# Weight pieces, input and landing buffers reordered in the opening steps of an attention block, and one remainder of the graph block moved from GpSimd to VectorE

### Which function is being tuned?

```python
# block 0: L0 (x is 128 x 64 x 384)
q, k, v = (split_heads(x @ w + b) for w, b in ((wq, bq), (wk, bk), (wv, bv)))
attn = softmax(q @ k.T * dh**-0.5 + adj)
x1 = rmsnorm(x + (attn @ v) @ wo + bo, alpha1, gamma1)
ff = silu(x1 @ w1 + b1) @ w2 + b2
x = layernorm(x + rmsnorm(x1 + ff, alpha2, gamma2))
# block 1: L1, two layers on h, starting from h = x
a = softmax(h @ h.T / sqrt(D)); delta = a * adj; attn = delta / (sum(delta) + 1e-10)
ctx = (attn * upper) @ (h @ wl.T + bl) + diag(attn) * (h @ ws.T + bs) + (attn * lower) @ (h @ wr.T + br)
h = relu(layernorm_affine(ctx))
out = layernorm(x + h)
```

### Which lines change?

In the attention block the input of step 0 is loaded, rounded and subtracted after the first two weight pieces instead of after six. TensorE no longer waits for all six pieces at the start: the queries wait for two, the keys for three, the values for five, the output product of body 1 for six. The twelve later pieces land in six buffers: the four of before and two cut out of the tanh, half and gate tiles, which are now one tensor, so that the six W1 pieces are loaded without a wait and only the W2 pieces wait for a buffer. In body 0 the VectorE and ScalarE order is rewritten: the softmax of both tiles comes with only two pieces' remainders ahead of it, three more come behind it, ahead of the heads' remainder, and the input's remainder of step 1 comes after the heads'. The last six pieces' remainders go into body 1, where VectorE makes one after each half of the output sum, one ahead of `left_x1T`, and one each in turns 2, 7 and 8 of the hidden loop; the hidden chunks wait for the W1 pieces, and each second chunk of the down product for its W2 piece. GpSimd's `start_res2` of body 1 waits for all 18 pieces. The x tiles of step 0 are loaded ahead of the later pieces.

In the graph block the remainder of layer one's input (`hT_lo[0]`) is made by VectorE straight from PSUM, in place of GpSimd from the copy in SBUF; it stands behind the context moments of layer one. The transposes of layer two, which write the same banks, now wait for that remainder where they waited for ScalarE's rounding. Some semaphores are merged, and three are shared by both blocks; these lines, and others that only pass arguments, are left out here.

```diff
@@ -70,7 +70,7 @@
-PIECES_FIRST, PIECES_LATE = W1 // 2, FC
+PIECES_ALL, PIECES_FIRST, PIECES_UP = WROWS // 2, W1 // 2, W2 // 2
...
@@ -164,9 +164,10 @@
-        tanh = sb("tanh", [P, 2, STEP])
-        half = sb("half", [P, 2, STEP])
-        gate = sb("gate", [P, 2, STEP])
+        ffn = sb("ffn", [P, 3, 2, STEP])
+        tanh, half, gate = (ffn[:, n, :, :] for n in range(3))
+        ffn0, ffn1 = (ffn[:, :, :, :].rearrange("p a b n -> p (a b n)")[:, n * 2 * D:(n + 1) * 2 * D]
+                      .rearrange("p (r d) -> p r d", d=D) for n in range(2))
...
@@ -180,19 +181,19 @@
-        late_stage = [b[:, :, :].rearrange("p t d -> p (t d)") for b in (res2, x_gamma, normed, squares)]
-        late = len(late_stage)
+        big = [b[:, :, :] for b in (squares, res2, x_gamma, normed)]
+        landing = dict(zip(range(PIECES_FIRST, PIECES_ALL),
+                           (big[0], ffn0, ffn1, *big[1:], ffn0, ffn1, *big[1:], big[1])))
 
         def piece(n):
 
-            landed = scratch[:, n * 2 * D:(n + 1) * 2 * D] if n < PIECES_FIRST else late_stage[(n - PIECES_FIRST) % late]
-            return landed.rearrange("p (r d) -> p r d", d=D)
-
-        first_in = [sem(f"first_in{n}") for n in range(PIECES_FIRST)]
-        late_in = [sem(f"late_in{n}") for n in range(late)]
+            if n < PIECES_FIRST:
+                return scratch[:, n * 2 * D:(n + 1) * 2 * D].rearrange("p (r d) -> p r d", d=D)
+            return landing[n]
+
+        piece_in = [sem(f"piece_in{n}") for n in range(PIECES_ALL)]
         const_in, row_in, consts = sem("const_in"), sem("row_in"), sem("consts")
         w_rounded, w_left = sem("w_rounded"), sem("w_left")
-        passed_pe, passed_dve, passed_pool = sem("passed_pe"), sem("passed_dve"), sem("passed_pool")
         x_loaded = sig("x_loaded", 1, 16)
         xT_loaded = sig("xT_loaded", 1, 16)
         near_loaded = sig("near_loaded", 1, 16)
...
@@ -277,33 +282,34 @@
-            for n in range(PIECES_FIRST):
-                sp.dma_start(piece(n), weights[:, n * 2 * D:(n + 1) * 2 * D]).then_inc(first_in[n], 16)
-            sp.wait_ge(consts, 3)
+            def load_pieces(first, end):
+                for n in range(first, end):
+                    if n >= PIECES_UP:
+                        sp.wait_ge(w_left, {12: 8, 13: 9, 14: 10, 15: 11, 16: 12, 17: 15}[n])
+                    sp.dma_start(piece(n), weights[:, n * 2 * D:(n + 1) * 2 * D].rearrange("p (r d) -> p r d", d=D))\
+                        .then_inc(piece_in[n], 16)
+
+            load_pieces(0, 2)
             load_xT(0)
-
-            def load_late(m):
-                n = PIECES_FIRST + m
-                if m >= late:
-                    sp.wait_ge(w_left, n - late + 1)
-                sp.dma_start(piece(n), weights[:, n * 2 * D:(n + 1) * 2 * D]).then_inc(late_in[m % late], 16)
+            load_pieces(2, PIECES_FIRST)
+            sp.dma_start(row[:, :, :], rows).then_inc(row_in, 16)
 
             def body(i, a, f, e, n):
                 if a is not None:
                     load_near(a)
                 if n is not None:
                     load_xT(n)
+                if f is not None and e is None:
+                    load_pieces(PIECES_ALL - 1, PIECES_ALL)
+                if a is not None and f is None:
+                    load_x(a)
                 if f is None and a is not None:
-                    sp.dma_start(row[:, :, :], rows).then_inc(row_in, 16)
-                    for m in range(late):
-                        load_late(m)
+                    load_pieces(PIECES_FIRST, PIECES_UP)
                 if a is not None:
                     for t in range(TILES):
                         swap_values(a, t)
-                    sp.wait_ge(x_gamma_done.sem, x_gamma_done.upto(a - 1))
-                    sp.wait_ge(consts, 3)
-                    sp.dma_start(x_in[:, :, :], x.rearrange("(s t p) d -> s p t d", t=TILES, p=P)[a])\
-                        .then_inc(x_loaded.sem, 16)
+                if a is not None and f is not None:
+                    load_x(a)
                 if e is not None:
                     sp.wait_ge(z_normed.sem, z_normed.upto(e))
                     sp.wait_ge(consts, 3)
...
+                    load_pieces(PIECES_UP, PIECES_ALL - 1)
 
             pipeline(sp, body)
             sp.wait_ge(stored.sem, stored.upto(STEPS - 1))
...
@@ -327,7 +332,6 @@
-            pe.wait_ge(w_left, PIECES_FIRST)
...
@@ -349,13 +353,17 @@
-            def output(f):
+            def output(f, e):
+                if e is None:
+                    pe.wait_ge(w_left, PIECES_FIRST)
...
 
             def queries(a, f):
+                if f is None:
+                    pe.wait_ge(w_left, 2)
                 pe.wait_ge(xT_left.sem, xT_left.upto(a))
                 pe.wait_ge(c_left.sem, c_left.upto(a - 1))
@@ -366,6 +374,8 @@
+                else:
+                    pe.wait_ge(w_left, 3)
                 for m in range(KC):
                     if m == 1:
                         pe.wait_ge(q_act.sem, q_act.upto(a, 0))
...
+            def values(a, f, t):
+                if f is None:
+                    pe.wait_ge(w_left, 5)
                 if t == 0:
...
-            def hidden_chunk(f, c, a):
+            def hidden_chunk(f, c, a, e):
                 if c == 0:
-                    pe.wait_ge(w_left, PIECES_FIRST + PIECES_LATE)
+                    if e is None:
...
@@ -461,7 +474,9 @@
                 if f is not None:
-                    output(f)
+                    output(f, e)
                 if a is not None:
                     queries(a, f)
...
@@ -509,16 +524,10 @@
-            for n in range(PIECES_FIRST):
-                act.wait_ge(first_in[n], 16)
-                act.activation(w_hi[:, 2 * n:2 * n + 2, :], piece(n), ACT.Copy).then_inc(w_rounded, 1)
-            act.wait_ge(const_in, 32)
-            act.wait_ge(consts, 6)
-
-            def round_late(m):
-                n = PIECES_FIRST + m
-                act.wait_ge(late_in[m % late], 16 * (m // late + 1))
-                act.activation(w_hi[:, 2 * n:2 * n + 2, :], piece(n), ACT.Copy).then_inc(w_rounded, 1)
+            def round_pieces(first, end):
+                for n in range(first, end):
+                    act.wait_ge(piece_in[n], 16)
+                    act.activation(w_hi[:, 2 * n:2 * n + 2, :], piece(n), ACT.Copy).then_inc(w_rounded, 1)
 
             def round_xT(n):
                 act.wait_ge(xT_loaded.sem, xT_loaded.upto(n))
...
+            round_pieces(0, 2)
             round_xT(0)
+            round_pieces(2, PIECES_FIRST)
+            act.wait_ge(const_in, 32)
+            act.wait_ge(consts, 6)
+
+            act.wait_ge(w_left, PIECES_FIRST)
 
             def body(i, a, f, e, n):
                 if f is not None:
...
+                    if e is None:
+                        round_pieces(14, 15)
                     round_x1T(f)
+                if f is None and a is not None:
+                    round_pieces(PIECES_FIRST, 9)
                 if n is not None:
                     round_xT(n)
+                if f is None and a is not None:
+                    round_pieces(9, 10)
+                    for t in range(TILES):
+                        exps(a, t)
+                    round_pieces(10, 11)
+                    for t in range(TILES):
+                        copy_probT(a, t)
+                    round_pieces(11, 12)
+                    for t in range(TILES):
+                        round_heads(a, t)
+                    round_pieces(12, 14)
+                if f is not None and e is None:
+                    round_pieces(15, 16)
                 for c in range(FC):
                     if f is not None:
                         tanh_chunk(f, c)
                         if c:
                             round_chunk(f, c - 1)
-                    elif a is not None:
-                        round_late(c)
-                    if a is not None:
+                    if a is not None and f is not None:
                         if c == 1:
                             exps(a, 0)
                         if c == 2:
...
+                    if e is None and f is not None and c in (6, 7):
+                        round_pieces(c + 10, c + 11)
...
+            left_pieces(0, 2)
             left_xT(0)
+            left_pieces(2, PIECES_FIRST)
+            dve.wait_ge(consts, 6)
+            dve.wait_ge(w_left, PIECES_FIRST)
 
             def body(i, a, f, e, n):
                 if f is not None:
                     add_output(f, 0)
+                    if e is None:
+                        left_pieces(12, 13)
                     add_output(f, 1)
+                    if e is None:
+                        left_pieces(13, 14)
                 if e is not None:
                     last_sum(e, 0)
                     last_sum(e, 1)
...
+                if f is not None and e is None:
+                    left_pieces(14, 15)
                 if f is not None:
```

(124 more changed lines are left out.)

4 lines of the change are left out of this document (1 added, 3 removed).

### What does the profiler show before the change?

One profiled execution on the slowest core, in us unless ns is written; L12 is line 12 of the kernel. 1 busy time (PEld: TensorE's weight loads), 2 busy tenths in 40 slices (PEclk: granted clock), 3 DMA queues, 4 the chain that ended last, 5 costly groups with the idle time before them and its releaser, 6 DMA issues. The chain is left out here.

```text
span 2330.5 us, 62415 instructions
## 1 busy us (share of the span) xinstructions
PE 2232.7 (96%) x21760; PEld 2112.6 (91%) x21760; DVE 1582.1 (68%) x3586; ACT 1139.0 (49%) x2748; POOL 655.1 (28%) x868
## 2 busy tenths in 40 slices
PE   4999999999999999999999995799999999999995
PEld 4999999999999999999999995798889888988884
DVE  5666766766766767767756764477777777777774
ACT  4555555555555555555555654243334333433342
POOL 0121221212212212112212211144444444444443
PEclk8999999999999999999999997899999999999998
DMA  5111111111111110110111102222223222322232
GB/s 183 30 43 35 35 43 35 35 43 35 35 47 31 38 47 28 42 43 28 42 43 31 39 29 89 67 80 81 77 75 93 79 77 75 95 77 77 75 86 56
DMA packets 118086, 133.88 MB, mean 57 GB/s; under 512 B 36128, under 2 KB 114336, under 8 KB 117792
## 3 DMA queue, kind: packets, MB, share of 16 engines
q1 hardware_dynamic: 118048, 133.39, 19.7%
HBM read 70.43 MB, written 25.17 MB: 41 GB/s over the span
## 5 line engine op out<-in xcount | busy, mean ns | idle before, releaser
L1131 PE MATMUL g_banks<-g_w_hi,g_hT_hi 128*128 128x384 f32 x1152 | 404.5, 351 | 13.0 <-issue 11.6
L1131 PE MATMUL g_banks<-g_w_lo,g_hT_hi 128*128 128x384 f32 x1152 | 390.2, 339 | 0.0
L1131 PE MATMUL g_banks<-g_w_hi,g_hT_lo 128*128 128x384 f32 x1152 | 389.9, 338 | 0.0
L750 DVE SCALAR_TENSOR_TENSOR gate<-tanh,half 128x256 f32<-128x256 f32 x384 | 197.1, 513 | 282.3 <-ACT tanh L578 281.4
L337 PE MATMUL hidden<-x1T_hi,w_hi 128*128 128x256 f32 x1056 | 305.6, 289 | 2.0 <-DVE x1T_lo L742 2.0
L576 ACT ACTIVATE half<-hidden,col 128x256 f32<-128x256 f32 x352 | 167.4, 475 | 282.1 <-PE hidden L337 281.3
L337 PE MATMUL hidden<-x1T_hi,w_lo 128*128 128x256 f32 x1056 | 296.9, 281 | 0.0
L337 PE MATMUL hidden<-x1T_lo,w_hi 128*128 128x256 f32 x1056 | 295.2, 280 | 0.0
L473 PE MATMUL y<-w_hi,h_hi 128*128 128x384 f32 x768 | 261.3, 340 | 0.0
L473 PE MATMUL y<-w_hi,h_lo 128*128 128x384 f32 x768 | 259.3, 338 | 0.0
L473 PE MATMUL y<-w_lo,h_hi 128*128 128x384 f32 x768 | 258.4, 336 | 0.0
(11 more groups left out here) (150 smaller groups left out, 5375.7 us busy)
## 6 DMA issues: line engine op xcount, KB each, us to landing
g_acc<-g_itself SPq DMA_DIRECT2D x256, 96.0 KB, 2.1
xT_in<-in_xT SPq DMA_DIRECT2D x32, 384.0 KB, 3.1
scratch<-scratch SPq DMA_DIRECT2D x128, 96.0 KB, 2.1
x_in<-in_x SPq DMA_DIRECT2D x32, 384.0 KB, 3.1
mid<-normed SPq DMA_DIRECT2D x32, 384.0 KB, 2.7
g_m_in<-mid SPq DMA_DIRECT2D x32, 384.0 KB, 3.3
g_m_res<-mid SPq DMA_DIRECT2D x32, 384.0 KB, 3.7
out<-g_result SPq DMA_DIRECT2D x32, 384.0 KB, 2.5
```

Source lines behind the costliest of these rows:

```text
L750: dve.scalar_tensor_tensor(out=gate[:, c % 2, :], in0=tanh[:, c % 2, :], scalar=1.0, in1=half[:, c % 2, :], op0=ALU.add, op1=ALU.mult).the ...
L1131: mm = pe.matmul(banks[:, 3 + n % 3, 0:D], x[:, k, t * P:(t + 1) * P], w[:, r + k, :], start=(q == 0), stop=(q == len(terms) - 1))
```

### How long did it take before?

| | |
|---|---|
| device time, median of 3 runs | 2334.21 us |
| lowest and highest of them | 2329.6 and 2334.32 us |
| device time of the profiled execution | 2332.24 us |
| its span | 2330.5 us |
| TensorE busy | 2232.7 us (96%) |
| VectorE busy | 1582.1 us (68%) |
| ScalarE busy | 1139.0 us (49%) |
| GpSimd busy | 655.1 us (28%) |
| mean granted TensorE clock | 0.982 |
| bytes moved | 133.88 MB, mean 57 GB/s |

### What was predicted before the run?

The prediction took TensorE to bound the kernel, busy nearly all the time outside the openings and the seam. Its terms: 2334.2 - 13.5 (three opening waits) + 1 (body 1) - 1 (seam) = 2320.7 us; predicted 2320.5, range 2313 to 2328.

### Faster or slower?

Run time went down by 0.73%.

The changed kernel takes 2315.62 us (median of 4 runs, 2313.92 to 2316.83) where the kernel before takes 2334.24 us (2329.6 to 2334.32). The ratio is 0.9927, 95% interval 0.9914 to 0.9939: faster by 14 to 20 us. The medians are 18.6 us apart, the two profiled executions 16.0 us in their spans, so what follows explains 16 us.

A forecast was written before the change was run, and what follows sets the result against it.

The forecast's parts named there:

- the first two terms: Attention opening: 4.5 to 5 us off the wait for the first input, about 5.5 us off that for the scaled softmax tiles.
- The earlier input: Attention opening: input after two pieces instead of six, four fewer transfers ahead, takes 4.5 to 5 us off TensorE's 14.2 us wait.
- The softmax: Attention opening: about five pieces fewer on VectorE between scores and second transpose, about 5.5 us off the 10.2 us wait.
- The heads' remainder: Attention opening: two pieces and the next input's remainder go from ahead of it, about 3 us off the 4.7 us wait.
- Body 1: Attention block: the six W2 pieces now lie here, where VectorE has room but for a turn or two: +1 us.
- The graph block: At the seam the first remainder takes 1 us less: -1 us; VectorE has room for 0.95 us more per step.
- The way to the other side: Graph block: remainder delays VectorE's bias sums or the transposes, 0.95 us exposed in each of 32 steps, +30 us, 2351 us; slower 0.05.

### Why was the prediction right in direction and short in size?

The forecast was 2320.5 us, 2313 to 2328, faster at 0.87: a gain of 13.7 us. The time is 2315.62 us, a gain of 18.6 us by the medians and of 16.0 us in the profiled executions. The main cause of the gain is the one named: work of VectorE that TensorE waited for in the first 50 us went behind what TensorE needs. The same matmul, the first behind body 1's output product, starts at 40.55 us in place of 54.71, 14.2 us sooner: 4.0 from the first input, 8.8 from the three waits behind the scores (softmax, copied probabilities, heads' remainder), and 1.5 from the clock, at which the change did not aim. With all twelve later pieces back in the old order in the first body, and the rest changed, the kernel took 2322.82 us, ratio to the kernel before 0.9960 in place of 0.9927, and the three waits behind the scores were 14.5 us in place of 7.8. That the forecast came so near is in part luck: it had the first two terms too large, and left out the copied probabilities, the clock and the second step of the graph block.

- **The earlier input** was put at 4.5 to 5 us. TensorE's wait fell from 14.2 to 10.2 us: 4.0. With the input alone behind six pieces again it was 14.5 us, with the wait for all six pieces alone put back 14.9 us. Right, a little large: four transfers at the 1.1 us that it had read are 4.4 us, and the input's load now waits for VectorE's memset and is issued at 4.45 us, and ScalarE stands idle for 0.57 us ahead of rounding it.
- **The softmax** was put at 5.5 us. The wait fell from 10.2 to 5.7: 4.5. Right in mechanism: with only the remainders put back between the softmax operations it was 9.1 us. The size was taken as if all five were out of the way, but two were only moved ahead of the first tile's bias, which starts behind the second of them, at 24.17 us, about 0.5 us after the scores are there. The other 0.5 us of the miss is not explained.
- **The heads' remainder** was put at 3 us; 4.7 fell to 1.3, 3.4 us. The count was off: it let two pieces and the next input go, but seven pieces stood between the second scaled tile and the last heads' remainder, and three do now. Another 0.9 us came from the wait for the copied probabilities, which the sum had left out.
- **Six buffers** were not given a price of their own. With four landing buffers and the new order the waits of the opening were the same, and the kernel took 2312.56 us, ratio 0.9922. With six and the old order the three waits were 2.1 us shorter than before, but the earlier loads and start stand beside the buffers there. So in the new order they are worth nothing, and whether they help the old one is not shown alone.
- **The clock** was missing from the sum. In the profiled executions it took 1.2 us at the start, gave 2.7 at the output product and took 1.5 in step 1 of the graph block. None of the three is a sure effect, see below.
- **Body 1** was put at +1 us; TensorE has one new wait, of 0.8 us. The size held, but the cause is another than VectorE's added work: a GpSimd operation that now falls on the same time as VectorE's last `h_lo` (rows below). With all pieces in the first body this wait was absent.
- **The graph block** was put at -1 us, for the first product. There the wait fell by 0.8 us (5.2 to 4.4). The sum missed step 1: the prediction said that TensorE never waited for GpSimd in the steady steps, and took the first step for the only other. This is the step of the prediction that failed. In step 1 GpSimd made the remainder behind four small operations of the norm. GpSimd and then TensorE in the kernel before:

```profile
1483.44 0.22 POOL L1425 TENSOR_SCALAR g_offset<-g_offset 128x2 f32<-128x2 f32 x1 [0.20 <-POOL g_offset L1422]
1483.62 1.81 POOL L1410 TENSOR_TENSOR g_hT_lo<-g_hT,g_hT_hi 128x768 fp32r<-128x768 f32 x1
```

```profile
1485.54 0.66 PE L1131 MATMUL g_banks<-g_w_hi,g_hT_hi 128*128 128x384 f32 x1 [4.62 <-issue]
```

and VectorE, then TensorE, in the changed one:

```profile
1466.60 0.96 DVE L1342 TENSOR_TENSOR g_hT_lo<-g_banks,g_hT_hi 128x768 fp32r<-128x768 f32 x1
```

```profile
1467.66 0.66 PE L1180 MATMUL g_banks<-g_w_hi,g_hT_hi 128*128 128x384 f32 x1 [1.80 <-issue]
```

The profile put both waits of the kernel before down to "issue", not to GpSimd, so they cannot be found by the engine named; the end of the remainder, 0.1 us ahead of the product, shows them. The gain there is 2.8 us of waiting. 1.95 us of it is the queue: from VectorE's `g_moments` to the start of the remainder it was 2.28 us and is 0.33. 0.85 us is the shorter operation. The slower clock behind it took about half of the 2.8 us back in the profiled execution. With the remainder alone back on GpSimd the kernel took 2317.95 us, ratio 0.9941 against 0.9927, which the noise does not part; but both waits were back at 5.2 and 4.6 us.

- **The way to the other side**, 0.95 us exposed in each step of the graph block, did not come about. 760 us of steady steps, before and after (busy us and instructions of PE, PEld, DVE, ACT, POOL; PEclk; DMA share; GB/s):

```profile
1506.40:2266.40 760.00, 760.00 (x6008) 676.63 (x6008) 567.79 (x1435) 295.08 (x705) 330.96 (x469) 1.00 0.29 80
```

```profile
1490.00:2250.00 760.00, 760.00 (x6008) 676.63 (x6007) 591.81 (x1465) 295.79 (x705) 277.38 (x439) 1.00 0.29 80
```

TensorE is busy all the time in both, with the same 6008 matmuls. VectorE's 24 us more and GpSimd's 54 us less cost and save nothing.

What stays open: the end of the attention block to the first graph transposes is 0.8 us shorter in the profile. In six other executions with the same seam the wait there was 19.1 to 19.6 us (19.1 in the changed kernel, 19.9 before). The change in semaphores was not tried alone.

### What carries over to other kernels?

At the opening of a pipeline, list what each engine does ahead of the operation that the bottleneck waits for, and put off whatever has its first reader later; here this was worth more than buffers or faster transfers. Give each first use its own wait, but move the load order with it: either alone left the first matmul where it was. When an operation moves to another engine, look at the first steps apart from the steady ones: there the queue in front of it can cost more than its duration (here 1.95 us against 0.85), and the profile may call that wait "issue".

### What did the runs show of the hardware?

**The clock behind a gap differs between executions of the same code.** The attention block of the changed kernel and of the one with only the graph remainder put back is the same program. Two stretches of each (columns as above), first the changed kernel:

```profile
30.00:40.00 10.00, 7.42 (x119) 6.49 (x118) 7.41 (x12) 4.60 (x8) 0.00 (x0) 0.66 0.40 122
40.00:50.00 10.00, 10.00 (x79) 10.00 (x78) 6.74 (x11) 5.63 (x13) 0.90 (x2) 1.00 0.28 86
```

```profile
30.00:40.00 10.00, 7.59 (x111) 7.07 (x112) 6.06 (x9) 4.24 (x7) 0.00 (x0) 0.50 0.48 138
40.00:50.00 10.00, 10.00 (x74) 10.00 (x74) 5.76 (x11) 5.37 (x13) 0.90 (x2) 0.92 0.21 70
```

TensorE did the same behind the softmax gap (7.64 us from the first transposes to the output product in both), but the granted clock rose to 2.4 GHz only after the output product in the second, which took 5.6 us in place of 3.2. At the start, of 54 query and key products 27 ran at 1.2 GHz in the changed kernel and 19 in the other; 14 before, and 27 with the input last. In step 1 of the graph block, behind the same wait of 1.8 us, three executions of the same graph code took 6.0 us from the first product of step 1 to that of step 2, and three 8.7 to 8.8 us (18 products at 1.2 GHz), the changed kernel's among these. So one to three us of a single trace at each opening are chance. The Trainium skill, "TensorE: Matmul & The Clock Gate", Part 1: The HAM clock gate, says that the number of slow matmuls at the start of one kernel varies from run to run; these traces agree (27 and 19), and show the same behind a gap in the middle.

**A GpSimd operation can hold a VectorE operation, which then looks long and not late.** In body 1 of the changed kernel GpSimd's `start_res2`, which now waits for all pieces, starts at 71.32 us and `add_gamma` behind it. VectorE's gate, mostly 0.42 us, takes 1.86 us and ends behind `add_gamma`. TensorE does not wait behind that hold, but it does behind the next: `start_res1`, which needs the `x_in` that is loaded behind `add_gamma`, falls on the last `h_lo`, which takes 1.72 us in place of 0.42, and TensorE waits for it. Where all pieces were done in the first body, `start_res2` ran at 54.58 us, ahead of the hidden loop, and TensorE had no such wait. GpSimd's, VectorE's and TensorE's timeline there:

```profile
73.12 1.84 POOL L926 TENSOR_TENSOR x_gamma<-x_in,row 128x768 f32<-128x768 f32 x1
...
73.39 1.86 DVE L776 SCALAR_TENSOR_TENSOR ffn<-ffn 128x256 f32<-128x256 f32 x1 [2.14 <-ACT ffn L587]
...
78.34 1.84 POOL L933 TENSOR_TENSOR res<-x_in,row 128x768 f32<-128x768 f32 x1 [3.38 <-DMA x_in<-in_x]
...
78.74 1.72 DVE L782 TENSOR_TENSOR h_lo<-ffn,h_hi 128x256 fp32r<-128x256 f32 x1
...
80.61 0.41 PE L488 MATMUL y<-w_hi,h_hi 128*128 128x384 f32 x1 [0.77 <-DVE h_lo L782]
```

The same in the kernel before, at the first graph step, for an operation on two elements:

```profile
1462.81 2.13 POOL L1410 TENSOR_TENSOR g_hT_lo<-g_hT,g_hT_hi 128x768 fp32r<-128x768 f32 x1 [18.39 <-DMA g_row<-in_rows]
...
1463.52 1.45 DVE L1294 TENSOR_SCALAR g_shift<-g_peak 128x2 f32<-128x2 f32 x1
```

and with the remainder on VectorE, in the changed kernel:

```profile
1449.70 0.17 DVE L1352 TENSOR_SCALAR g_shift<-g_peak 128x2 f32<-128x2 f32 x1
```

1.45 us against 0.17, and it ended 0.03 us behind GpSimd's operation. With the remainder alone put back on GpSimd in the changed kernel the same operation took 1.45 us again. It was long in 31 of its 64 runs in the kernel before, and each of the 31 ended within 0.1 us of the end of a GpSimd operation. The Trainium skill, "SBUF — State Buffer", section "SBUF: two separate sides", says that VectorE, in some operations, among them those with two inputs in SBUF, and GpSimd take a shared pair of ports as an exclusive lock for a whole instruction; these rows agree.
